# End of the attention in another order: norm and mask ahead of the division, spread scores ahead of weighted values

## What was changed

TensorE takes `spread(1)`, `spread(2)` and `spread(3)` earlier: the first ahead of the projection of tile 0, the second right behind it, the third ahead of the transposes of tile 1's sums. The weighted values of group 1 of tile 1 come behind the projection. VectorE makes norm and mask of tile 0 ahead of the division of tile 1, and masks unit 0 ahead of the copy of tile 1's transposed attention (`oT`). No instruction is added or taken away.

```diff
@@ TensorE
             weigh_values(1, 0)
             turn_attended(0)
+            pe.wait_ge(S["exp_done"], 6)
+            spread(1, first_bank[1], 0)
+            pe.wait_ge(S["wo_loaded"], 16)
+            project(0)
+            spread(2, first_bank[2], 0)
             pe.wait_ge(S["masked"], 4)
             weigh_values(1, 1)
-            pe.wait_ge(S["wo_loaded"], 16)
-            project(0)
-            pe.wait_ge(S["exp_done"], 6)
-            spread(1, first_bank[1], 0)
             pe.wait_ge(S["masked"], 5)
             weigh_values(1, 2)
             pe.wait_ge(S["masked"], 6)
             weigh_values(1, 3)
-            spread(2, first_bank[2], 0)
+            pe.wait_ge(S["z_leaky"], 1)
+            spread(3, first_bank[3], 0)
             pe.wait_ge(S["sums_copied"], 2)
             turn_sums(1, range(3))
             pe.wait_ge(S["sums_copied"], 3)
             turn_sums(1, range(3, 4)).then_inc(S["sums_ps"], 1)
-            pe.wait_ge(S["z_leaky"], 1)
-            spread(3, first_bank[3], 0)
             keep_warm(WARM_DIVIDE, 7)
             turn_attended(1)
@@ VectorE
             copy_sums(1, 0, 3)
             copy_sums(1, 3, 4)
-            divide_attended(1)
...
             norm_and_mask(0)
+            divide_attended(1)
+            dve.wait_ge(S["mask_ready"], 1)
+            next_unit(0, 0)
             dve.wait_ge(S["oT_ps"], 2)
             dve.tensor_copy(oT[:, :, P:T], PS[:, attended_bank[1], 0:D]...).then_inc(S["oT_ready1"], 1)
-            dve.wait_ge(S["mask_ready"], 1)
-            next_unit(0, 0)
             next_unit(1, 0)
             dve.wait_ge(S["y_ready"], 2)
             moments(1, PS[:, 2, 0:D])
```

More of the change, by code:

```diff
@@ L1194, in node_scores, with next_unit @@
                                                 ALU.mult, ALU.add)
+            def next_unit(n, m):
+                dve.wait_ge(S["z_leaky"], n % OWN_UNITS + 1)
+                mask_and_min(n, m)
             norm_and_mask(0)
+            divide_attended(1)
+            dve.wait_ge(S["mask_ready"], 1)
+            next_unit(0, 0)
             dve.wait_ge(S["oT_ps"], 2)
@@ L1199, in _ @@
                             ).then_inc(S["oT_ready1"], 1)
-            def next_unit(n, m):
-                dve.wait_ge(S["z_leaky"], n % OWN_UNITS + 1)
-                mask_and_min(n, m)
-            dve.wait_ge(S["mask_ready"], 1)
-            next_unit(0, 0)
             next_unit(1, 0)
```

## The computation

```python
x = layernorm(x + attention(x) @ w_out.T + b_out)           # 256 rows, 16 heads
# graph attention, twice, 8 heads: adj is x itself
e = leaky_relu(self[:, :, None] + neigh[:, None, :], 0.2)
alpha = softmax(e + -1e10 * (1.0 - adj), axis=-1)
out = elu(alpha @ feat + b)
x = layernorm(x + out)
x = layernorm(x + experts(x) + shared(x))
```

## Baseline

| | us |
|---|---|
| median of 3 runs | 113.9 |
| lowest and highest | 113.41, 114.15 |
| span of the profiled execution, slowest core | 112.0 |
| spans of the 8 cores | 111.1 to 112.0 |
| PE busy | 103.9 (93%) |
| DVE busy | 75.1 (67%) |
| ACT busy | 64.4 (58%) |
| granted TensorE clock, all cores | 0.995 to 1.000 |

### Its profile

One profiled execution on the slowest core, in us unless ns is written; L12 is line 12 of the kernel. 1 busy time (PEld: TensorE's weight loads), 2 busy tenths in 40 slices (PEclk: granted clock), 3 DMA queues, 4 the chain that ended last, 5 costly groups with the idle time before them and its releaser, 6 DMA issues.

```text
span 112.0 us, 2074 instructions; the slowest of 8 cores (111.1 to 112.0 us)
## 1 busy us (share of the span) xinstructions
PE 103.9 (93%) x769; PEld 76.0 (68%) x773; DVE 75.1 (67%) x205; ACT 64.4 (58%) x156; POOL 15.5 (14%) x29
## 2 busy tenths in 40 slices
PE   7999999999999899799899999999999999999950
PEld 2343676777776658466775475666999999999830
DVE  2202999756944798999668876489997597752222
ACT  3330464575785999996659941389665367016210
POOL 7000293037530202000000001020000000000000
PEclk9999999999999999999999999999999999999999
DMA  2999669999999989960000000000000000000001
GB/s 48 206 260 278 202 146 395 267 269 320 314 325 352 337 315 331 293 225 20 6 0 0 0 0 0 0 0 3 6 0 0 0 0 0 6 0 0 0 0 47
DMA packets 4095, 13.92 MB, mean 124 GB/s; under 512 B 821, under 2 KB 2229, under 8 KB 3958
## 3 DMA queue, kind: packets, MB, share of 16 engines
q1 hardware_dynamic: 3798, 13.27, 38.7%
q10 hardware_dynamic: 288, 0.52, 2.1%
HBM read 13.66 MB, written 0.13 MB: 123 GB/s over the span
## 4 chain that ended last, share of the span: by engine, by line
PE 61%; DVE 22%; ACT 11%; issue 3%; POOL 0%; DVEq 0%; ACTq 0%
PE PS L966 13%; PE PS L982 11%; PE PS L558 6%; ACT work L400 5%; PE PS L717 3%; PE PS L975 3%; ACT work L391 3%; PE PS L567 2%; DVE work L1020 2%; PE PS L672 2%; DVE negm L1052 2%; PE PS L707 2%; PE PS L655 2%; PE PS L603 1%; PE PS L680 1%
## 5 line engine op out<-in xcount | busy, mean ns | idle before, releaser
L966 PE MATMUL PS<-w,spare 128*128 128x352 f32 x96 | 18.4, 338 | 0.2 <-DVE w L1088 0.2
L966 PEld LDWEIGHTS PS<-w,spare 128*128 128x128 f32 x96 | 15.7, 189 | 0.8 <-issue 0.4
L558 PE MATMUL PS<-const-bfloat16-1.0 128*128 128x512 bf16 x41 | 13.6, 463 | 0.9 <-PEq L1426 0.8
L982 PE MATMUL PS<-probs,work 128*128 128x256 f32 (+1 forms) x56 | 13.3, 381 | 0.0
L400 ACT ACTIVATE work<-work,gmin 128x256 f32<-128x256 f32 x24 | 12.0, 511 | 0.2
L982 PEld LDWEIGHTS PS<-probs,work 128*128 128x128 f32 (+1 forms) x56 | 10.2, 190 | 1.4 <-issue 0.3
L1318 DVE SCALAR_TENSOR_TENSOR qk<-gy,comb,PS 128x176 f32<-128x176 f32 x20 | 7.0, 392 | 5.9 <-PE PS L966 5.9
L391 ACT ACTIVATE work<-PS,self 128x256 f32<-128x256 f32 x24 | 9.2, 493 | 2.5 <-PE PS L634 2.5
L1131 DVE CUSTOM_DVE_ANT_0 work<-work,mk 128x256 f32<-128x256 f32 x24 | 9.0, 419 | 1.4 <-ACT work L391 1.4
L558 PEld LDWEIGHTS PS<-const-bfloat16-1.0 128*128 128x128 bf16 x45 | 4.9, 114 | 6.6 <-issue 4.7
L538 ACT ACTIVATE gy<-PS 128x352 f32<-128x352 f32 x10 | 4.6, 462 | 7.8 <-PE PS L966 7.8
(11 more groups left out here) (198 smaller groups left out, 191.1 us busy)
## 6 DMA issues: line engine op xcount, KB each, us to landing
probs<-in_wdown SPq DMA_DIRECT2D x1, 3584.0 KB, 15.2
wg_sb<-in_wgate SPq DMA_DIRECT2D x2, 1760.0 KB, 14.7
wu_sb<-in_wup SPq DMA_DIRECT2D x2, 1760.0 KB, 19.6
wqkv_sb<-in_wqkv ACTq DMA_DIRECT2D x2, 256.0 KB, 4.4
gw<-in_gatw SPq DMA_DIRECT2D x1, 371.0 KB, 6.8
xT_sb<-in_xT SPq DMA_DIRECT2D x2, 128.0 KB, 4.4
wqkv_sb<-in_wqkv SPq DMA_DIRECT2D x1, 256.0 KB, 6.3
x<-in_bvo SPq DMA_DIRECT2D x1, 256.0 KB, 7.0
```

The costliest lines, as they stand in the source:

```text
L558: pe.matmul(PS[:, bank, 0:cols], warm[:, 0:P], warm[:, 0:cols], start=True, stop=True, skip_group_check=True)
L966: mm = pe.matmul(PS[:, bank + c % 2, 0:CH], a, b, start=(n == 0), stop=(n == len(terms) - 1))
L982: mm = pe.matmul(PS[:, 4, 0:D], hidT[0:n, i, :], wd_sb[0:n, i, :], start=False, stop=(i == NHT - 1), skip_group_check=True)
```

## Timing with the edit

Change in run time: +0.32%.

| | before | after |
|---|---|---|
| median, us (12 executions of each) | 113.89 | 114.18 |
| ratio, 95% interval | | 1.0032 [1.0018, 1.0046] |
| span of the profiled execution, slowest core | 112.0 | 112.1 |
| that execution's own time | not given | 113.86 |
| PE, DVE, ACT busy, us | 103.9, 75.1, 64.4 | 103.9, 75.5, 64.9 |

The account below looks back on a forecast made before the run. One chain through tile 1 of the attention was taken as the bound; 0.33 us from the sums and up to 0.1 from unit 0's mask, about 0.4 us later, gave 114.3 us, range 113.5 to 114.9.

Parts of the forecast that it names:

- The bound: Chain through tile 1 of the attention, from the sums' transposes to the first transposed weights, sets the time; nothing is removed.
- The gain of ScalarE: Leaky scores start about 1.38 us earlier, exps(0) gains 0.5 us; the gain ends at exps(2), which needs tile 1's features.
- The sums: On PE, spread(3) ahead of tile 1's sums' transposes makes them start 0.33 us later, ending about 38.4 instead of 38.05.
- Norm and mask ahead of the division: On VectorE, tile 0's norm and mask fit into the wait before tile 1's division; little is won.
- Unit 0's mask ahead of the oT copy: On VectorE, unit 0's mask holds the oT copy until about 39.75, costing up to 0.1 us.

## Afterwards

### Why the kernel became 0.36 us slower, and where the prediction split it wrongly

The main cause, by the runs: TensorE now takes spread(2) ahead of tile 1's last weighted values and spread(3) ahead of the transposes of tile 1's sums, so these sums are ready 0.32 us later, and they are the head of the chain that sets the end. With spreads 1 and 2 alone early the sums were ready 0.20 us later than before, and the end came 0.21 us later; with spread(3) early on top of them and VectorE's order left as before, both came 0.32 us later. VectorE's new order adds 0.04 us to that: 0.36 us in all. Times here are taken from the start of spread(0) on each core, and the end is that of the last matmuls.

The bound. The prediction said that one chain bounds this part: sums' transposes, division, oT copy, projection of tile 1, features, first transposed weights. It held. In all eight kernels the time from the start of the oT copy to the end of the last matmuls is 68.74 to 68.76 us, so every delay of the copy reached the end whole.

The gain of ScalarE. The prediction said that the exponentials start 0.5 us earlier and that this ends at the features. Measured: they start 0.67 us earlier, and behind unit 1 ScalarE waits 0.70 us for the features of PE, so that the exponentials of unit 2 start some 0.2 us later than before. The gain reached nothing; ScalarE's idle time ahead of the leaky scores fell from 2.5 to 1.4 us and the kernel still took longer.

The sums. The prediction added one spread of 0.43 us, less a wait of 0.1 us, and had the transposes of the sums end 0.33 us later. Measured: 0.32. For the change as a whole this sum is right, since TensorE has one spread more ahead of those transposes and no wait is left there. But the reason is the step that failed: it charged all of it to spread(3). Spread(3) alone in front costs 0.11 to 0.12 us. Moving spread(2) from behind to in front of the last weighted values costs 0.20: these values end 0.43 us later, the copy of the sums had 0.24 us to spare, and 0.19 is left. In the kernel before, spread(2) ran while PE would have waited for that copy; once it had moved, PE waited there, and spread(3) came into this wait. It takes 0.43 us, 0.32 of them out of the wait. So with spread(3) put back behind the sums the kernel still ended 0.24 us late. In the kernel before, with spread(3) moved alone, the cost is again 0.12 us, but by another sum: it follows spread(2) directly, the two take 0.67 us instead of 0.43 for one, and of the 0.24 more PE had 0.12 to spare. The prediction's sum, 0.43 less 0.1, would have been wrong there.

Norm and mask ahead of the division. The prediction said that they fit into VectorE's wait for the sums. They do not, and this is a second step that failed. With VectorE's order alone changed, the sums come as early as before and the division starts 0.20 us late: norm and mask can start only when GpSimd's inverse deviation is ready, 0.4 us before the sums are, and they hold VectorE for 0.65 us. In the change this is hidden, because the sums come 0.32 us late and the mask would let the division start 0.10 us before them. Two delays of the division, 0.20 us by VectorE's order and 0.31 by TensorE's, stand side by side and only the longer counts. Measured at the end, undoing TensorE's whole order gives back 0.13 us, undoing VectorE's 0.04, and undoing both 0.36. Spread(3) put back alone gives 0.12, since it leaves the 0.20 us of spread(2), about as long as VectorE's delay.

Unit 0's mask ahead of the oT copy. The prediction allowed up to 0.1 us. Measured from the division to the oT copy: 1.28 to 1.29 us in the old order, 1.31 to 1.32 in the new, so 0.03 to 0.04 us. In the wait for PE's transposes, norm and mask of tile 0 had taken 0.65 us up to the copy (timeline of the kernel before, VectorE):

```profile
38.71 0.40 DVE L1105 TENSOR_SCALAR x<-xres,meanvar,rstd 128x256 f32<-128x256 f32 x1
...
39.36 0.42 DVE L1198 COPY oT<-PS 128x256 f32<-128x256 f32 x1
```

Unit 0's two instructions take 0.69 us in their place (changed kernel):

```profile
38.76 0.41 DVE L1130 CUSTOM_DVE_ANT_0 work<-work,mk 128x256 f32<-128x256 f32 x1
...
39.45 0.42 DVE L1204 COPY oT<-PS 128x256 f32<-128x256 f32 x1
```

What the engines' order means here. The Trainium skill ("TensorE: Matmul & The Clock Gate", section "Step-by-step: what each phase is for") says that TensorE's matmuls stay in program order and that only weight loads are pulled ahead. For the matmuls this case agrees: in the kernel before, the attention's last exponentials, which spread(1) waits for, ended at 33.10 us, and it ran at 35.39, as it stood behind the projection in the list. Put ahead, it took the place that the weighted values of group 1 had had, and these took its place behind the projection, where they too needed 0.43 us. So spread(1) alone early changed the end by nothing.

The forecast was 114.3 us, 0.4 above the kernel before, and 114.18 was measured. It was met by a sum of the right size with wrong shares, and the delay by norm and mask, which it put at nothing, stayed hidden behind the sums; in part that is luck. Whoever followed its reason and took back spread(3) alone would keep two thirds of the loss: with that edit the kernel ended 0.24 us later than before.

### What to carry to other kernels

A piece of work that stands behind the last matmuls whose result is copied, and ahead of the wait for that copy, may be free there. One place earlier it delays the copy: here spread(2) cost 0.20 of its 0.43 us. Before moving such a piece, ask how much of the wait it covers, and how much slack the engine that copies has. When two limits end within a few hundredths of a microsecond, undo each alone and both together; the chain names only one, and here taking that one away, VectorE's order, gave back 0.04 us of 0.36. Time for an engine that does not set the end, here ScalarE with 0.67 us, is worth something only up to its next input from the chain.

### What the runs showed of the hardware

- Two spreads in a row cost less than two apart. One pair of matmuls of line 634 holds PE for 0.43 to 0.44 us until the next kind starts (35.12 to 35.56); two pairs in a row took 0.67 (36.67 to 37.34), so the second added 0.24. The weighted values (line 689) act alike: 16 records take 0.57 us, 32 take 1.01 (35.82 to 36.83 in the kernel before), 48 take 1.44 (35.56 to 37.00), so each 16 add 0.43 to 0.44 and each block some 0.14 once. Why a change of kind costs this was not tried.
- On VectorE a recorded end is not the earliest start of the next instruction: with spread(3) put back the reciprocals' record starts at 38.11 us, the mask's ends at 37.90 + 0.29 = 38.19. A tie of recorded ends, as 38.08 and 38.10 in the change, was in truth a difference of 0.10 us.
- Between the 8 cores the changed stretch repeats to 0.05 us, while the moment at which a core enters it differs by over 1 us (31.1 to 32.3). Differences of 0.1% could be read from one profiled execution each, where the timed intervals were 0.1 to 0.6% wide on either side.
